# Two graph layers on one core: the group loops written out, and one operand of layer 0's picks read from PSUM

## The chip, the core and the metric

One NeuronCore of one Trainium2 chip runs the whole kernel in one launch. The engines are TensorE (PE, with its weight loads as PEld), VectorE (DVE), ScalarE (ACT), GpSimd (POOL) and SyncE (SP); SP, ACT and POOL also issue DMAs, and 16 DMA engines move the data. The metric is device time in microseconds, lower is better.

## The reference, cut to what matters

```python
# 50000 nodes, 50000 edges (src, dst sorted by dst), D = 128, float32
h  = relu(layernorm(x))
t  = h @ W_node + b_node;  e = edge_attr @ W_edge + b_edge
msgs = rsqrt(out_deg[src]) * rsqrt(in_deg[dst]) * relu(t[src] + e)     # degrees are counts + 1
x  = x + relu(segment_sum(msgs, dst) + relu(t + root) / in_deg)
h  = relu(layernorm(x))
agg = segment_sum((h * norm)[src], dst) * norm                         # norm = max(in_deg, 1) ** -0.5
o  = concat([h, agg], 1) @ weight + bias
x  = x + o / sqrt(sum(o * o, axis=1))
```

## The kernel before

Nodes and edges are padded to 98 groups (GROUPS) of four tiles (T) of 128 rows. Five stages follow one another: (1) counts of senders by one-hot matrices (`one_hots` on DVE, `histogram` on PE); (2) the first layernorm and `t = h @ W_node`, written as rows of 129 numbers (the last is the sender's scale) to table0 in HBM; (3) tables that depend on dst; (4) layer 0; (5) layer 1.

In a layer, POOL gathers the table's rows of each edge's sender, four indirect DMAs of 128 rows for a group (L626). Edges are sorted by receiver, so the sum over the edges of one tile of receivers is a product with 0/1 matrices that DVE makes, the *picks*: `picks` (L859 inside it) compares a row of the numbers 0 to 127 (`iota`) with the receiver of each edge, for two windows of edges always and for a third only if the register `third` asks for it (13 of 98 groups in each layer). PE's `sums` multiplies them with a ring of 32 tiles of messages (L1092). The ring places and `third` are loaded from memory into registers; every other number of a group follows from its index.

In layer 0 a group also needs the edges' product with W_edge (`affine`, L1048), the gathered rows added to it by an identity matmul (L1121), the messages (ACT, L1273), then, from the sums in PSUM: three scales (DVE, L892, `scales`), `q` (ACT, L1251), `v` (DVE, L911), `x1` (DVE, L925), layernorm statistics (L934, L896) and the rows of table1 (ACT, L1283). Sums of a group lie 256 columns apart in a pair of PSUM banks, 2 and 3 or 6 and 7 by turns. Per group the DMAs move the edges, the rows of table0 both in order and gathered, x, x1 out and table1 out: four transfers of 512 rows x 128 and two of 512 rows x 129 float32 numbers, 1.577 MB in all.

Waits between engines are semaphores with running counts. What sets the order of layer 0: sums of group n wait for its picks, for the messages of group n + 3, and for `v` of group n - 2, which frees the pair of banks; POOL's gather of group g waits for the messages of group g - 7. In layer 1 the gathers write straight to the ring, and POOL waits for the sums of group g - 5.

Each engine's group loop goes through `rounds`: 16 steps written out, then a loop on the engine of 10 passes with 8 steps each, then the last 2 groups and the lag written out. In the loop, group numbers, waits' values and addresses are worked out in registers (FUSED_REGOPS and the like in the trace). POOL's loops are written out already. A general path for edges that are not sorted lies behind `If(bad_n > 0)` and doesn't run here.

Of the kernel before, what the change touches and what calls it, by code (L numbers as in the profile page):

```python
# [12 lines left out]
P = 128  # L13
D = 128
NODES = 50000
T = 4
GROUPS = -(-NODES // (P * T))
# [9 lines left out]
U = 8  # L27
# [8 lines left out]
def gnn_kernel(nc: bass.Bass, x, edgeT, srcT, dstT, dst_cur, dst_next, dst_first, group_tile_in, tile_no_in,  # L36
# [22 lines left out]
    with ctx:  # L59
# [146 lines left out]

        def rounds(eng, step, lag):

            full = GROUPS // U
            for i in range(PEEL):  # L210
                for u in range(U):
                    step(i, u)
            with eng.Fori(PEEL, full) as i:
                for u in range(U):
                    step(i, u)
            for s in range(full * U, GROUPS + lag):
                step(s // U, s % U)
# [85 lines left out]
                deg[:, which, :].rearrange("p (h b) -> p b h", b=LOW // P),  # L303
                bank[2 + k][:, 0:TILES].rearrange("p (b h) -> p b h", b=LOW // P), extra, None, op)

        def pair(par):

            return banks[:, (2, 6)[par]:(2, 6)[par] + 2, :].rearrange("p b f -> p (b f)")

        def scale_of(which, n, j):  # L310

# [75 lines left out]
        def general_vector(dve, layer):  # L387
# [11 lines left out]
            if layer == 0:  # L399
                after(V.tensor_copy(dst_f[:, :], dst_i[:, :]))  # L400
                split_ids(after, 1, dst_i)

                def receive_step(i, u):
                    g = grp(i, u, 0)
                    if g:
                        one_hots(dve, g, 1)

                rounds(dve, receive_step, 0)
                dve.wait_ge(S["hist_done"], 2 * GROUPS)
                degrees(1, 1, 1.0, ALU.add)  # L410
                degrees(1, 2, 1.0, ALU.max).then_inc(S["deg_sum"], 1)
                dve.wait_ge(S["deg_sum"], 3)
                V.reciprocal(cols[:, :, 0], deg[:, 1, :])
                dve.wait_ge(S["deg_sqrt"], 3)
                V.reciprocal(cols[:, :, 1], dsq[:, 1, :])
                after(V.reciprocal(cols[:, :, 2], dsq[:, 2, :]))
                after(V.tensor_scalar(cols[:, :, :], cols[:, :, :], -1.0, None, ALU.add))
                after(V.memset(flat(gath[:, 0, :, :]), 0.0))
                V.memset(gath[:, 0, :, D:], 1.0)
                rows_of(after, dst_i, dst_i)  # L420
                after(V.tensor_copy(dst_row[:, :], dst_i[:, :]))
            else:
                V.memset(flat(gath[:, 0, :, :]), 0.0)
# [62 lines left out]
        def general_products(pe, layer):  # L486
            w = (W0, D)[layer]
            z = {n: S[f"z{layer}_{n}"] for n in ("idx", "edge", "emm", "tgt", "msg", "same")}

            if layer == 0:  # L490
                def receive_step(i, u):
                    g = grp(i, u, 0)
                    if g:
                        histogram(pe, g, 1)

                rounds(pe, receive_step, 0)

            def tile(k):

                pe.wait_ge(z["idx"], k + 1)  # L500
                if layer == 0:
                    pe.wait_ge(z["edge"], k * 16 + 16)
                    nc.tensor.matmul(bank[7][:, 0:D], ones3[:, :], bias4[:, 1, 0, :], start=True, stop=False)
                    nc.tensor.matmul(bank[7][:, 0:D], z_edge[:, :], we[:, :], start=False, stop=True)
                nc.tensor.transpose(bank[5][:, 0:P], z_node[:, :], ident[:, :]).then_inc(z["emm"], 1)

                if layer == 0:
                    pe.wait_ge(z["msg"], k + 1)
                pe.wait_ge(z["tgt"], k * 5 + 2)
                nc.tensor.matmul(bank[6][:, 0:w], z_same[:, :], z_msg[:, 0:w], start=True,  # L510
                                 stop=True).then_inc(z["same"], 1)

            with pe.Fori(0, TILES) as k:
                tile(k)
            if layer == 0:

                pe.wait_ge(S["z0_reset"], 1)
# [171 lines left out]
        def _(dve):  # L689
# [156 lines left out]
            ins.then_inc(S["rel_used"], 1)  # L846
            dve.wait_ge(S["rel_used"], 1)
            dve.wait_ge(S["tables_rdy"], 2)

            def third_of(n):  # L850

# [1 line left out]

            rel_flat = rel[:, :, :, :].rearrange("p g w j -> p (g w j)")

            def picks(n, third, par, ready):

                def some(first, size):
                    return V.tensor_tensor(  # L859
                        pick[:, par, first:first + size, :],  # L860
                        iota[:, 0:P].unsqueeze(1).to_broadcast([P, size, P]),
                        rel_flat[:, bass.ds(n * (SPAN * T) + first, size)].unsqueeze(2).to_broadcast([P, size, P]),
                        ALU.is_equal)

                some(0, T)
                with dve.If(third > 0):
                    some(2 * T, T)
                some(T, T).then_inc(ready, 1)
# [10 lines left out]
            def layer0_step(i, u):  # L879
# [7 lines left out]
                if now:  # L887
                    n, slot, r = now

                    dve.wait_ge(S["seg_done"], n + 1)  # L890
                    found = pair(slot % 2).rearrange("p (j f) -> p j f", j=T)[:, :, D:WM]
                    V.tensor_scalar(scales[:, bass.ds(n * T, T), :], found, 1.0, None,  # L892
                                    ALU.add).then_inc(S["l_scale"], 1)
                if last:
                    for j in range(T):
                        ins = V.bn_aggr(mv[:, mslot, j, :], bnst[:, mslot % 2, j, :])  # L896
# [2 lines left out]
                if p:  # L899
                    third = third_of(p[0])  # L900

                    need(dve, S["seg_done"], p[0] - 1)
                    picks(p[0], third, p[1] % 2, S["pick_rdy"])
                if last:
                    dve.wait_ge(S["l_sd"], m + 1)
                    V.reciprocal(rstd1[:, at], sd[:, mslot, :]).then_inc(S["l_rs"], 1)
                if now:
                    dve.wait_ge(S["q_rdy"], n + 1)
                    dve.wait_ge(S["l_scale"], n + 1)
                    for j in range(T):  # L910
                        ins = V.scalar_tensor_tensor(v[:, j, :], pair(slot % 2)[:, j * 256:j * 256 + D],  # L911
                                                     scale_of(1, n, j), q[:, slot % 2, j, :],
                                                     ALU.mult, ALU.add)
                    ins.then_inc(S["v_rdy"], 1)
# [25 lines left out]
            def layer1_step(i, u):  # L940
# [11 lines left out]
                if n:  # L952
                    n, slot, r = n
                    third = third_of(n)

                    need(dve, S["o_seg"], n - 1)
                    picks(n, third, slot % 2, S["o_pick"])
                n = grp(i, u, 2)
                if n:
                    n, slot, r = n  # L960
# [43 lines left out]
        def _(pe):  # L1004
# [79 lines left out]

                return pe.value_load(wide[0:1, bass.ds(n, 1)], min_val=0, max_val=1)

            def sums(layer, place, third, par, out, done):

                w, apart = ((WM, 256), (D, D))[layer]

                def add(j, k):
                    return mm(out[:, j * apart:j * apart + w], pick[:, par, k * T + j, :],  # L1092
                              ring_flat[:, k * w:][:, bass.ds(place[j], w)],
                              start=k == 0 and j * apart % 512 == 0, stop=True, skip_group_check=True)

                for j in range(T):
                    add(j, 0)
# [7 lines left out]
            def layer0_step(i, u):  # L1105
# [17 lines left out]
                if n:  # L1123
# [6 lines left out]
                    else:  # L1130
                        pe.wait_ge(S["msg_rdy"], n + REACH)
                    need(pe, S["v_rdy"], n - 1)
                    sums(0, place, third, slot % 2, pair(slot % 2), S["seg_done"])


            pe.wait_ge(S["tables_rdy"], 2)
# [8 lines left out]
            def layer1_step(i, u):  # L1145
# [29 lines left out]
                if m:  # L1175
# [13 lines left out]
                        pe.wait_ge(S["o_again"], i + (u + REACH - 2) // 8 + 1)  # L1189

                    need(pe, S["o_agg"], n - 1)
                    sums(1, place, third, slot % 2, bank[4 + slot % 2], S["o_seg"])


            pe.wait_ge(S["v_rdy"], GROUPS)
# [215 lines left out]
```

## Time and profile before

| | |
|---|---|
| median of 3 runs | 1530.5 us (1528.68 to 1531.53) |
| profiled execution | 1530.37 us; its span from the first to the last instruction 1528.3 us |
| busy share of the span | PE 84%, PEld 68%, DVE 76%, ACT 60%, POOL 64% |
| mean granted TensorE clock | 0.948 of full speed |
| layer 0 | first scales at 398.8 us, last at 968.6 us |
| layer 1 | first gather at 981.0 us, end of the span at 1528.3 us |

A row of the timeline gives the start in us, the us it took, engine, line, operation and tiles, how many were merged (x4), and in brackets the idle time of the engine before it with what ended it. "issue" is time in which the engine waited for nothing that the profile shows.

### The profile page before, as it was taken

Reading aid. Unit: us, or ns where it says so; the run is one execution under the profiler, and the core shown is the slowest. Engines: PE = TensorE matmul, PEld = TensorE weight load, DVE = VectorE, ACT = ScalarE, POOL = GpSimd, SP = SyncE. Lnnn points to the kernel's source line nnn. Section 1 sums busy time; section 2 is a strip of 40 time slices with the busy share of each in tenths; the row PEclk is TensorE's granted clock in tenths of the full one; section 3 lists DMA queues with packets and bytes.
Section 4 is the critical chain, followed back from the end, with each engine's and each line's share of the span. In section 5 each row is a group of like instructions: output and inputs, shape, how many; then the busy total and the mean of one; then the engine's idle time right before and its main releaser. Section 6 shows DMA issues by size and latency. Waiting matters only on the chain.

```text
span 1528.3 us, 41081 instructions
## 1 busy us (share of the span) xinstructions
PE 1283.5 (84%) x8866; PEld 1037.9 (68%) x8867; DVE 1165.6 (76%) x4329; ACT 922.4 (60%) x3289; POOL 983.4 (64%) x1278
## 2 busy tenths in 40 slices
PE   7999699994988777877768778179998998988987
PEld 4555577772766555655556556179988888888987
DVE  7777767668588777787778778448887788778887
ACT  0000477771577766676667667446776677677776
POOL 0000699996777777766667660277777777777771
PEclk9999799997999999998999999579999999999999
DMA  4000498883799888988889887415555555555553
GB/s 119 0 0 0 140 287 281 281 261 108 226 306 278 267 263 262 285 262 248 247 269 276 247 247 236 158 51 148 160 150 149 147 153 146 146 149 144 156 146 109
DMA packets 267774, 286.92 MB, mean 188 GB/s; under 512 B 27227, under 2 KB 179654, under 8 KB 267658
## 3 DMA queue, kind: packets, MB, share of 16 engines
q1 hardware_dynamic: 148490, 131.12, 29.4%
q10 hardware_dynamic: 94080, 102.99, 19.5%
q0 software_dynamic: 25088, 51.63, 14.0%
q14 instruction: 87, 0.71, 0.2%
q8 instruction: 29, 0.48, 0.1%
HBM read 182.66 MB, written 102.96 MB: 187 GB/s over the span
## 4 chain that ended last, share of the span: by engine, by line
PE 28%; DVE 22%; POOL 20%; issue 20%; DVEq 4%; DMA 3%; ACT 1%; ACTq 1%; SPq 0%; POOLq 0%
POOL ring L626 12%; PE bank L292 9%; POOL h L644 8%; PE bank L1048 7%; PE bank L1092 7%; DVE v L911 5%; DVE bnst L934 4%; DVE x L925 4%; DMA ring<-table,src_use 3%; DVE pick L859 2%; DVEq L852 1%; PE bank L1170 1%; DVE mv L896 1%; PE bank L1172 1%; DVE scales L892 1%
## 5 line engine op out<-in xcount | busy, mean ns | idle before, releaser
L1092 PE MATMUL bank<-ring,pick 128*128 x3344 | 443.8, 289 | 181.1 <-DVE v L911 115.2
L1092 PEld LDWEIGHTS bank<-ring,pick 128*128 128x128 f32 x3344 | 413.9, 200 | 264.5 <-issue 263.9
L626 POOL DMA_INDIRECT ring<-table,src_use x392 | 397.9, 1015 | 184.0 <-issue 174.8
L626 POOL DMA_INDIRECT gath<-table,src_use x392 | 400.7, 1022 | 165.6 <-issue 119.6
L859 DVE TENSOR_TENSOR pick<-iota,rel 128x512 f32<-128x512 f32 x418 | 270.1, 690 | 195.4 <-PE bank L1092 144.6
L644 POOL TENSOR_SCALAR h<-xb,rs,nb 128x128 f32<-128x128 f32 x392 | 173.1, 454 | 164.9 <-DVE nb L762 164.8
L1251 ACT ACTIVATE q<-ya,scales 128x128 f32<-128x128 f32 x392 | 125.4, 390 | 168.9 <-DVE scales L892 166.3
L1311 ACT ACTIVATE agg<-bank,scales 128x128 f32<-128x128 f32 x392 | 112.1, 368 | 153.4 <-PE bank L1092 152.7
L1283 ACT ACTIVATE h<-x,bi,sc 128x128 f32<-128x128 f32 x392 | 161.4, 493 | 0.6 <-ACT h L1283 0.5
L1048 PE MATMUL bank<-w,hT 128*128 128x128 f32 x784 | 155.5, 280 | 7.1 <-issue 4.9
L1048 PE MATMUL bank<-w,aT 128*128 128x128 f32 x784 | 151.6, 275 | 0.0
L292 PE MATMUL bank<-high_hot,low_hot 128*128 128x196 bf16 x784 | 144.8, 355 | 1.9 <-DVE high_hot L281 1.9
L1048 PEld LDWEIGHTS bank<-w,hT 128*128 128x128 f32 x784 | 118.8, 192 | 14.5 <-issue 10.6
L292 PEld LDWEIGHTS bank<-high_hot,low_hot 128*128 128x128 bf16 x784 | 83.4, 118 | 63.6 <-DVE high_hot L281 31.2
L1048 PEld LDWEIGHTS bank<-w,aT 128*128 128x128 f32 x784 | 119.0, 192 | 0.0
L1048 PE MATMUL bank<-we,edge 128*128 128x128 f32 x784 | 117.1, 294 | 0.0
L1338 ACT ACTIVATE junk<-x 128x128 f32<-128x128 f32 x392 | 114.9, 296 | 2.3 <-DVE x L947 2.3
L1273 ACT ACTIVATE ring<-bank,gath 128x128 f32<-128x128 f32 x418 | 115.7, 356 | 0.0
L1048 PEld LDWEIGHTS bank<-we,edge 128*128 128x128 f32 x784 | 98.3, 197 | 23.8 <-issue 23.8
L1048 PE MATMUL bank<-wn,hT 128*128 128x128 f32 x784 | 114.4, 289 | 0.0
L989 DVE SCALAR_TENSOR_TENSOR x<-x,inv,xb 128x128 f32<-128x128 f32 x392 | 111.7, 348 | 3.4
L1048 PEld LDWEIGHTS bank<-wn,hT 128*128 128x128 f32 x784 | 95.7, 192 | 22.4 <-issue 22.4
(121 smaller groups left out, 2007.6 us busy)
## 6 DMA issues: line engine op xcount, KB each, us to landing
xb<-in_x SPq DMA_DIRECT2D x196, 256.0 KB, 4.5
table<-ya ACTq DMA_DIRECT2D x98, 258.0 KB, 3.7
ya<-table SPq DMA_DIRECT2D x98, 258.0 KB, 4.0
edge<-in_edgeT SPq DMA_DIRECT2D x98, 256.0 KB
x_dram<-x ACTq DMA_DIRECT2D x98, 256.0 KB, 2.9
table<-h ACTq DMA_DIRECT2D x98, 256.0 KB
xb<-x_dram SPq DMA_DIRECT2D x98, 256.0 KB
out<-x ACTq DMA_DIRECT2D x98, 256.0 KB
```

The lines of the kernel that those rows point to most:

```text
L292: ins = nc.tensor.matmul(bank[2 + k][:, half * HIGH:(half + 1) * HIGH], low_hot[:, slot % 2, half * P:(half + 1) * P, j], high_hot[:, slot ...
L626: pool.indirect_dma_start(out=dst, out_offset=None, in_=table, in_offset=bass.IndirectOffsetOnAxis(ap=col, axis=0)).then_inc(landed, 16)
L644: ins = G.tensor_scalar(h[:, slot, j, :], xb[:, g % 8, j, :], rs[:, slot, j:j + 1], nb[:, slot, j:j + 1], ALU.mult, ALU.add)
L859: return V.tensor_tensor(pick[:, par, first:first + size, :], iota[:, 0:P].unsqueeze(1).to_broadcast([P, size, P]), rel_flat[:, bass.ds(n ...
L989: ins = V.scalar_tensor_tensor(x1[:, slot, j, :], x1[:, slot, j, :], inv[:, slot, j:j + 1], xb[:, eighth(u, 7), j, :], ALU.mult, ALU.add)
L1048: ins = mm(out_bank[:, j * D:(j + 1) * D], rows[:, j * P:(j + 1) * P], w, start=b is None and j == 0 and w is pairs[0][1], stop=True, skip ...
L1092: return mm(out[:, j * apart:j * apart + w], pick[:, par, k * T + j, :], ring_flat[:, k * w:][:, bass.ds(place[j], w)], start=k == 0 and j ...
L1251: ins = A(q[:, slot % 2, j, :], ya[:, slot, j, 0:D], ACT.Relu, scale=scale_of(0, n, j))
L1273: ins = A(msgs[:, place, 0:D], edge_bank(slot)[:, j * D:(j + 1) * D], ACT.Relu, scale=gath[:, eighth(u, 1), j, D:D + 1])
L1283: ins = A(h[:, slot, j, :], x1[:, slot, j, :], ACT.Relu, bias=bi1[:, slot, j:j + 1], scale=sc1[:, slot, j:j + 1])
L1311: ins = A(agg[:, slot % 2, j, :], bank[4 + slot % 2][:, j * D:(j + 1) * D], ACT.Copy, scale=scale_of(2, n, j))
L1338: ins = A(junk[:, j, :], x1[:, slot, j, :], ACT.Square, accum_out=ss[:, slot, j:j + 1])
```

## The change

`rounds` now writes out all GROUPS + lag steps, for every engine and every stage; the old form stays as `looped` for the general path alone. In layer 0 the sums of two tiles share a bank, 131 columns apart (`sums_out`), so that the first bank of each pair has its last 128 columns free; DVE copies `iota` there twice, once before layer 0, and layer 0's picks take that PSUM copy as their first operand. `rel`, the other operand, stays in SBUF, and layer 1's picks keep both operands in SBUF. As the sums now lie in two banks, the scales are taken by two DVE instructions in place of one.

```diff
         def rounds(eng, step, lag):
 
+            for s in range(GROUPS + lag):
+                step(s // U, s % U)
+
+        def looped(eng, step, lag):
+
             full = GROUPS // U
...
-        def pair(par):
-
-            return banks[:, (2, 6)[par]:(2, 6)[par] + 2, :].rearrange("p b f -> p (b f)")
+        def sum_bank(par, half):
+
+            return bank[(2, 6)[par] + half]
+
+        iota_at = 3 * P
+
+        def sums_out(layer, par, j):
+
+            if layer == 0:
+                return sum_bank(par, j // 2)[:, j % 2 * WM:j % 2 * WM + WM]
+            return bank[4 + par][:, j * D:(j + 1) * D]
...
+            for par in range(2):
+                link(V.tensor_copy(sum_bank(par, 0)[:, iota_at:iota_at + P], iota[:, 0:P]))
...
-            def picks(n, third, par, ready):
+            def picks(n, third, par, count, ready):
 
                 def some(first, size):
                     return V.tensor_tensor(
                         pick[:, par, first:first + size, :],
-                        iota[:, 0:P].unsqueeze(1).to_broadcast([P, size, P]),
+                        count.unsqueeze(1).to_broadcast([P, size, P]),
...
-                    found = pair(slot % 2).rearrange("p (j f) -> p j f", j=T)[:, :, D:WM]
-                    V.tensor_scalar(scales[:, bass.ds(n * T, T), :], found, 1.0, None,
-                                    ALU.add).then_inc(S["l_scale"], 1)
+                    for half in range(2):
+                        found = sum_bank(slot % 2, half)[:, 0:2 * WM].rearrange("p (j f) -> p j f", j=2)[:, :, D:]
+                        ins = V.tensor_scalar(scales[:, bass.ds(n * T + 2 * half, 2), :], found, 1.0, None,
+                                              ALU.add)
+                    ins.then_inc(S["l_scale"], 1)
...
-                    picks(p[0], third, p[1] % 2, S["pick_rdy"])
+                    picks(p[0], third, p[1] % 2, sum_bank(p[1] % 2, 0)[:, iota_at:iota_at + P], S["pick_rdy"])
...
-                        ins = V.scalar_tensor_tensor(v[:, j, :], pair(slot % 2)[:, j * 256:j * 256 + D],
+                        ins = V.scalar_tensor_tensor(v[:, j, :], sums_out(0, slot % 2, j)[:, 0:D],
...
-                    picks(n, third, slot % 2, S["o_pick"])
+                    picks(n, third, slot % 2, iota[:, 0:P], S["o_pick"])
...
-                w, apart = ((WM, 256), (D, D))[layer]
+                w, in_bank = ((WM, 2), (D, 4))[layer]
 
                 def add(j, k):
-                    return mm(out[:, j * apart:j * apart + w], pick[:, par, k * T + j, :],
+                    return mm(sums_out(layer, par, j), pick[:, par, k * T + j, :],
                               ring_flat[:, k * w:][:, bass.ds(place[j], w)],
-                              start=k == 0 and j * apart % 512 == 0, stop=True, skip_group_check=True)
+                              start=k == 0 and j % in_bank == 0, stop=True, skip_group_check=True)
```

## Rows read from the trace of the kernel before

**Rows 1.** The page, granted TensorE clock in 40 slices of the span.
```profile
PEclk9999799997999999998999999579999999999999
```
**Rows 2.** Stretches of layer 0 and layer 1: busy time, clock, DMA share, GB/s.
```profile
420.00:450.00 30.00, 27.15 (x176) 20.56 (x176) 27.77 (x120) 24.55 (x85) 23.04 (x23) 1.00 0.97 310
455.00:923.00 468.00, 363.61 (x2163) 271.53 (x2162) 356.86 (x1552) 323.58 (x1108) 326.83 (x321) 0.93 0.87 263
...
981.00:1528.00 547.00, 482.58 (x4024) 459.42 (x4024) 423.26 (x1091) 371.50 (x1581) 397.89 (x392) 0.97 0.51 142
```
**Rows 3.** The chain that ended last, longest pieces: start us, us, what.
```profile
10.80 141.99 PE bank L292 x768
...
501.40 3.02 issue
...
891.64 3.11 issue
```
**Rows 4.** Line L892, the scales of layer 0: count, ns, first and last start.
```profile
L892 DVE TENSOR_SCALAR scales<-bank x98: 170/171/172, 398.8 to 968.6; 128x12 f32 x80, 128x12 f32<-128x12 f32 x18
...
  PE bank L1092: 14.5, 1
```
**Rows 5.** Timeline of DVE in the steps written out.
```profile
424.47 0.17 DVE L892 TENSOR_SCALAR scales<-bank 128x12 f32<-128x12 f32 x1
...
429.21 0.17 DVE L892 TENSOR_SCALAR scales<-bank 128x12 f32<-128x12 f32 x1
```
**Rows 6.** Timeline of DVE around a jump back of its loop.
```profile
504.76 0.17 DVE L892 TENSOR_SCALAR scales<-bank 128x12 f32 x1 [3.36 <-issue]
...
507.32 1.36 DVE L859 TENSOR_TENSOR pick<-iota,rel 128x512 f32<-128x512 f32 x2 [2.10 <-issue]
...
511.80 0.17 DVE L892 TENSOR_SCALAR scales<-bank 128x12 f32 x1 [0.17 <-DVE bnst L934]
```
**Rows 7.** Timeline of PE around the same jump.
```profile
510.03 3.86 PE L1092 MATMUL bank<-ring,pick 128*128 x16 [5.45 <-DVE v L911]
```
**Rows 8.** Stretches before and after the same jump; columns as in rows 2.
```profile
484.50:500.40 15.90, 13.25 (x82) 9.48 (x81) 13.32 (x56) 12.14 (x42) 12.26 (x12) 1.00 0.95 289
...
507.40:514.00 6.60, 3.97 (x17) 3.66 (x17) 5.78 (x22) 3.76 (x15) 5.08 (x6) 0.58 0.80 224
```
**Rows 9.** Timeline of POOL: a gather as it mostly is, and a longer one.
```profile
403.62 0.95 POOL L626 DMA_INDIRECT gath<-table,src_use  x1 [0.30 <-issue]
404.87 1.33 POOL L626 DMA_INDIRECT gath<-table,src_use  x1 [0.30 <-issue]
```
**Rows 10.** Timeline of DVE beside them.
```profile
404.09 1.29 DVE L859 TENSOR_TENSOR pick<-iota,rel 128x512 f32<-128x512 f32 x2 [0.19 <-issue]
```
**Rows 11.** Timeline of all engines in layer 1: an addition with a PSUM operand beside a gather.
```profile
1019.57 0.68 DVE L947 TENSOR_TENSOR x<-bank,b_rows 128x512 f32<-128x512 f32 x1
...
1019.66 0.95 POOL L626 DMA_INDIRECT ring<-table,src_use  x1 [0.30 <-issue]
```
**Rows 12.** Groups of POOL, 403 to 575 us: busy us, mean ns, idle us before.
```profile
L626 POOL DMA_INDIRECT gath<-table,src_use x131 | 133.7, 1021 | 40.0 <-issue 37.2 <-DMA gath<-table,src_use 1.8 <-ACT ring L1273 0.9
```
**Rows 13.** All gathers of layer 0: ns min/median/max, first and last start.
```profile
L626 POOL DMA_INDIRECT gath<-table,src_use x392: 942/947/3062, 359.7 to 915.2; - x196
```
**Rows 14.** Groups of POOL, 985 to 1490 us (layer 1).
```profile
L626 POOL DMA_INDIRECT ring<-table,src_use x383 | 388.2, 1014 | 116.8 <-issue 107.6 <-DMA ring<-table,src_use 6.4 <-PE bank L1092 2.7
```
**Rows 15.** The page, groups of instructions: the picks of both layers.
```profile
L859 DVE TENSOR_TENSOR pick<-iota,rel 128x512 f32<-128x512 f32 x418 | 270.1, 690 | 195.4 <-PE bank L1092 144.6 <-issue 50.7
```
**Rows 16.** Timeline of DVE in stage 1, two groups one after the other.
```profile
20.97 0.69 DVE L281 TENSOR_TENSOR low_hot<-count,digits 128x1024 bf16<-128x1024 f16 x1 [0.25 <-PE bank L292]
...
22.39 0.69 DVE L281 TENSOR_TENSOR low_hot<-count,digits 128x1024 bf16<-128x1024 f16 x1 [0.26 <-PE bank L292]
```
**Rows 17.** The page, queues: packets, MB, share of the 16 engines.
```profile
q14 instruction: 87, 0.71, 0.2%
```
**Rows 18.** The page, DMA issues of the edges: KB each.
```profile
edge<-in_edgeT SPq DMA_DIRECT2D x98, 256.0 KB
```

More of the change, by code:

```diff
@@ L406, in receive_step @@
                         one_hots(dve, g, 1)
-                rounds(dve, receive_step, 0)
+                looped(dve, receive_step, 0)
                 dve.wait_ge(S["hist_done"], 2 * GROUPS)
@@ L494, in receive_step @@
                         histogram(pe, g, 1)
-                rounds(pe, receive_step, 0)
+                looped(pe, receive_step, 0)
             def tile(k):
@@ L1085, in third_of, with sums @@
                 return pe.value_load(wide[0:1, bass.ds(n, 1)], min_val=0, max_val=1)
-            def sums(layer, place, third, par, out, done):
-                w, apart = ((WM, 256), (D, D))[layer]
+            def sums(layer, place, third, par, done):
+                w, in_bank = ((WM, 2), (D, 4))[layer]
                 def add(j, k):
-                    return mm(out[:, j * apart:j * apart + w], pick[:, par, k * T + j, :],
+                    return mm(sums_out(layer, par, j), pick[:, par, k * T + j, :],
                               ring_flat[:, k * w:][:, bass.ds(place[j], w)],
-                              start=k == 0 and j * apart % 512 == 0, stop=True, skip_group_check=True)
+                              start=k == 0 and j % in_bank == 0, stop=True, skip_group_check=True)
                 for j in range(T):
@@ L1132, in layer0_step @@
                     need(pe, S["v_rdy"], n - 1)
-                    sums(0, place, third, slot % 2, pair(slot % 2), S["seg_done"])
+                    sums(0, place, third, slot % 2, S["seg_done"])
             pe.wait_ge(S["tables_rdy"], 2)
@@ L1191, in layer1_step @@
                     need(pe, S["o_agg"], n - 1)
-                    sums(1, place, third, slot % 2, bank[4 + slot % 2], S["o_seg"])
+                    sums(1, place, third, slot % 2, S["o_seg"])
             pe.wait_ge(S["v_rdy"], GROUPS)
```

## The prediction

> **What bounds the kernel now.** I read the stretches of the span first, then the chain that ended last, then the timelines of DVE, PE and POOL at the places which the chain names, and the groups of POOL last.
>
> Layer 0 is where the change can matter. From the first scales to the last it takes 569.8 us for 97 steps, 5.87 us a group [rows 4]. In the stretch of its loops no engine is full: of 468 us PE is busy 364, DVE 357, ACT 324, POOL 327, and the DMA engines 0.87 [rows 2]. So a wait sets the pace, and the chain names it: a piece of "issue" of about 3 us comes back nine times, from 501.40 to 891.64 us [rows 3], so every 48.8 us. That is one pass of the loops, eight groups at 6.10 us. The reader sees one such place in [rows 6 to 8]: DVE starts the scales 3.36 us late and its next picks another 2.10 us late, both for "issue" and no semaphore, and PE waits 5.45 us for the `v` that follows. Just after, the TensorE clock is granted at 0.58 of full speed over 6.6 us, between its levels of 1.2 and 2.4 GHz, where it had stood at 1.00; the span's slices show the same dips from a distance [rows 1]. Without the jump, two scales written out are 4.74 us apart [rows 5].
>
> POOL has a limit of its own. A gather takes 0.95 us and 0.30 of issue, 1.25 us, so 5.00 us a group; but some are longer [rows 9]. The long one starts 0.78 us after a pair of picks does and so inside them [rows 10]. In the early part of layer 0, where POOL hardly waits for others, 131 gathers take 133.7 + 40.0 us, 1.326 each or 5.30 a group [rows 12]. In layer 1 it is 388.2 + 116.8 over 383 gathers, 1.319 each or 5.27 a group, and hardly any of the idle part has a releaser [rows 14]: POOL bounds layer 1 throughout.
>
> The third limit is the DMA engines. A group of layer 0 moves 1.577 MB (six transfers like the 256 KB of the edges [rows 18], two of them with 129 columns for 128). At their busiest, 0.97 over 30 us, the engines moved 310 GB/s, 5.09 us a group [rows 2]; just before a jump they were 0.95 busy at 289 GB/s [rows 8].
>
> **The change, part by part.** *Loops written out, layer 0.* The jumps back go, with the slow clock behind them, and so does the register work that makes a looped step longer. On the engines alone a group would come down to 4.74 us [rows 5]. The second scales instruction costs nothing to 0.17 us (its own duration, no cover) [rows 4]; I take half, 0.09, since small DVE instructions overlap in part, and get 4.83. The 13 groups with a third window cost more and lie partly in the written-out start. That alone would be 97 x 4.83 = 469 us, 101 us less than now. But POOL and the DMA engines are not that fast.
>
> *Picks from PSUM.* As an instruction, a pick with one operand in PSUM should cost what it costs now: an addition of the same 128 x 512 shape with a PSUM operand takes 0.68 us [rows 11], the picks 690 ns [rows 15]. Bounds are minus 0.01 us and plus 0.17 a pick, as if a whole small instruction were added to it [rows 4]; I take zero, from the row of the same shape. The table of the Trainium skill (VectorE: DVE Perf Modes, section on the TRN2 errata) charges 62 cycles more for a PSUM source than for an SBUF one; that would be an estimated 0.13 us a group, or 2 us in all over the fifteen groups or so where DVE sets the pace. The rows differ from it.
>
> What the edit can do is shorten the gathers. In rows 11 a gather starts 0.09 us into that addition and takes 0.95 us all the same, where the one inside a pick with both operands in SBUF took 1.33 [rows 9, 10]. So I expect the picks to stop holding the gathers; `x1` (L925), with both operands in SBUF, can still hold one. I take 0.03 us a group for it between 0 and the present 0.30, as there is one such instruction for two picks and it starts after them: POOL's limit goes from 5.30 to 5.03 us.
>
> *DMA.* With POOL at 5.03 and the other engines at 4.83, a group every 5.03 us would need 314 GB/s, more than any stretch of layer 0 shows. So the DMA engines become the bound, and this gives back a part. Bounds: 310 GB/s [rows 2], and 296, which is 289 at 0.95 [rows 8] raised to 0.97; 5.09 to 5.33 us. I take 303, the middle, 5.20 us. The Trainium skill (DMA: Bandwidth & Descriptors, "Where 436 GB/s comes from") puts the HBM's limit for one core at about 358 GB/s; by that figure an estimated 4.4 us would do for a group, the DMA engines would not bind, and the time would be rival A's. The 0.97 busy share at 310 GB/s speaks against it here.
>
> *Sum for layer 0*: 97 x 5.20 = 504.4 against 569.8, 65.4 us less. The last six groups or so have no gathers beside them and go at 4.83: 6 x 0.37 = 2.2 less. The straight code is fetched once through, over the same DMA engines. One instruction queue moved 0.71 MB before, a part of it again and again [rows 17]; if that grows by two to three times, it is 0.7 to 1.4 MB, 2 to 5 us at 303 GB/s over the whole span, of which I count 2 in layer 0.
>
> *Two copies of iota* before layer 0: at most two such additions, 1.4 us. They are hidden, since DVE waits 14.5 us for PE's first sums anyway [rows 4]; without that cover they would cost 1.4.
>
> *Stage 1.* 98 groups take 141.99 us, 1.449 each [rows 3], and steps written out 1.42 [rows 16]: 98 x 0.025, about 2.3 us less, on the path. *Stage 2* is POOL's layernorm, written out already: nothing. *Layer 1*: POOL's 5.27 a group stays, because its picks stay in SBUF and POOL's loop had no jumps; what the others gain there is hidden behind POOL, and would be a saving only if the gathers were faster. Zero, with 6 us either way for gathers that meet the picks a little more or less often.
>
> *131 columns apart*: the same number of matmuls of the same size. Nothing in the trace has an odd start in a bank. Between nothing and PE's present lead of 5.20 - 4.83 us a group this is hidden; I take nothing.
>
> Total: 1530.4 - 65.4 - 2.2 + 2 - 2.3 = 1462 us. The profiled execution (1530.37) stands at the median of the runs (1530.5), so this holds for both.
>
> **The rivals.**
> A. The DMA engines don't bind, POOL does. The last gather starts at 359.7 + 2.1 (the long first one [rows 13]) + 391 x 1.257 = 853 us in place of 915; some five groups at 4.83 and a few us follow, so the last scales come at about 880, 88 us earlier, with stage 1 90: 1440. For it: the early groups ran at 4.74 with DMAs at 0.97. Against: that part drew on gathers made ahead.
> B. The PSUM operand changes nothing for the gathers: POOL at 5.30, 97 x 5.30 = 514, 56 less, in all 1473. For it: rows 9 to 11 are single cases of a hold that need not be due to the operand's place. Against: layer 1's additions run beside gathers in every group, and the longer gathers keep to the picks.
> C. Without pauses the three queues crowd each other and the rate stays at the 289 GB/s of rows 8: 5.46 a group, 530, 40 less: 1490.
> D. Fetching straight code stalls DVE as a jump does, 3.36 us, and as often as every four groups: 4.83 + 0.84 = 5.67, 550, 20 less: 1510. Against: the written-out groups of rows 5 have no such gap.
> E. Slower. Layer 1's picks stay in SBUF, and without register work between them DVE could fall into a rhythm in which each group's picks meet the start of two gathers rather than fewer. A hold is 0.38 us in rows 9; it loses 0.27 a group now (5.27 - 5.00). From 0.27 + 68 / 98 = 0.96 us a group on, so two and a half such holds, all of layer 0's gain is gone; at four it is 1.52 and 1530 - 68 + 122 = 1584. Against: two picks last 1.29 us, about one gather's period, so one hold is the rule.
> F. Gains and losses meet within 3 us of now: only if C and D come together.
>
> **How the numbers follow.** Forecast 0.60 (its own range 1451 to 1474 by 5.09 and 5.33 us), A 0.14, B 0.08, C 0.11, D 0.03, E 0.02, F 0.02. The range from 1440 to 1482 holds the forecast, B, nearly half of A and a part of C; some 0.2 is left out. A change within 0.2%, 3 us, could not be told from none. Faster: forecast, A, B, C, D, 0.96; same: F, 0.02; slower: E, 0.02.
>
> **What would show it.** No "issue" of 3 us at every eighth group and a granted clock near 1.00 in layer 0; gathers of layer 0 at about 0.955 us in the mean, those of layer 1 still at 1.014; a DMA share of 0.95 or more at 296 to 310 GB/s over the middle of layer 0, scales 5.2 us apart, the last some 500 us after the first; layer 1's length within 6 us. It would be wrong if DVE or PE idle at "issue" in straight code, if a load that is now early comes late, or if layer 1's gathers grow.

## The result, and the profile after

The changed kernel takes 1433.9 us (median of 4 runs, 1430.65 to 1435.68) against 1531.0 for the kernel before in the same comparison: a ratio of 0.9365, interval 0.9344 to 0.9385. The prediction was 1462 us with a range from 1440 to 1482. The direction was right; the size was not, and the time lies below the range.

Of the profiled spans, 1528.3 and 1431.4 us, the difference of 96.9 us falls apart like this:

| stretch | before | after | difference | predicted |
|---|---|---|---|---|
| start to first scales of layer 0 | 398.8 | 395.6 | -3.2 | -2.3 |
| first to last scales of layer 0 | 569.8 | 485.1 | -84.7 | -65.6 |
| last scales to first gather of layer 1 | 12.4 | 12.3 | -0.1 | 0 |
| first gather of layer 1 to the end | 547.3 | 538.4 | -8.9 | 0 |

The first and the last scales are in this row of line L908 (L892 before). It holds 196 instructions in place of the 98 of [rows 4], of 160 ns in place of 171.

```profile
L908 DVE TENSOR_SCALAR scales<-bank x196: 152/160/167, 395.6 to 880.7; 128x6 f32<-128x6 f32 x196
```

So 97 groups take 485.1 us, 5.00 each. The gathers are further apart, (855.5 - 355.3) / 391 = 1.279 us or 5.12 a group; the scales begin 40 us behind the first gather and end 25 behind the last, so they use up a part of that lead. The stalls are gone: in the longest pieces of the chain that ended last (start us, us, what) the "issue" of 3 us that came back every 48.8 us [rows 3] no longer stands in layer 0. Early on the chain runs over PE's sums, later over the landing of gathered rows.

```profile
10.85 136.99 PE bank L297 x768
...
434.30 2.96 PE bank L1109 x24
480.36 2.96 PE bank L1109 x24
...
661.88 6.06 DMA gath<-table,src_use
671.90 5.17 DMA gath<-table,src_use
...
722.63 5.25 DMA gath<-table,src_use
```

In the slices of the profile's page only one dip of the clock stood inside layer 0's loops (the 8 in [rows 1]); between 394 and 859 us there is none now. A stretch of 300 us of layer 0 (columns as in [rows 2]) has the granted clock at 0.99, where the loops of the kernel before had 0.93 [rows 2]. DVE is almost full in it, 281 of 300 us, and the DMA engines stand at a share of 0.99 with 319 GB/s, more than the 310 of [rows 2]:

```profile
PEclk9999799999699999999999997699999999999999
```
```profile
460.00:760.00 300.00, 266.33 (x1653) 198.85 (x1652) 281.32 (x1285) 255.55 (x871) 228.69 (x235) 0.99 0.99 319
```

What waits there is in the list of waits of 400 to 850 us (us in total, times, longest). PE's wait for gathered rows to land is what is new; in the kernel before PE waited for `v`, as in [rows 7], 93.0 us in the same stretch and 11.8 now.

```profile
PEld bank L1138 <- DMA gath<-table,src_use: 37.8, 38, 2.6
PE bank L1138 <- DMA gath<-table,src_use: 30.6, 32, 2.4
```

A gather is held by a pick no more. In the timelines of DVE and POOL below, the gathers at 526.78 and 530.52 us start inside a pair of picks and take 0.94 us, where the one that starts inside picks in [rows 9, 10] takes 1.33. (One that is under way when the picks start, like the first of [rows 9], was not held before either.) The gather at 533.02 us, 0.09 us after `x1` (L942, both operands in SBUF) began, takes 1.41. The scales of two groups without a third window are 529.83 - 525.07 = 4.76 us apart.

```profile
525.07 0.23 DVE L908 TENSOR_SCALAR scales<-bank 128x6 f32<-128x6 f32 x2
...
525.73 1.29 DVE L874 TENSOR_TENSOR pick<-bank,rel 128x512 f32<-128x512 f32 x2
...
529.83 0.23 DVE L908 TENSOR_SCALAR scales<-bank 128x6 f32<-128x6 f32 x2
...
530.48 1.29 DVE L874 TENSOR_TENSOR pick<-bank,rel 128x512 f32<-128x512 f32 x2
...
532.93 0.68 DVE L942 SCALAR_TENSOR_TENSOR x<-v,xb 128x512 f32<-128x512 f32 x1
```
```profile
526.78 0.94 POOL L639 DMA_INDIRECT gath<-table,src_use  x1 [0.30 <-issue]
...
530.52 0.94 POOL L639 DMA_INDIRECT gath<-table,src_use  x1 [0.30 <-DMA gath<-table,src_use]
...
533.02 1.41 POOL L639 DMA_INDIRECT gath<-table,src_use  x1 [0.30 <-issue]
```

The groups of POOL, 403 to 575 us and then layer 1, answer to [rows 12] and [rows 14] (busy us, mean ns, idle us before): 974 ns for 1021 in layer 0, and in layer 1, whose picks were not changed, 991 for 1014.

```profile
L639 POOL DMA_INDIRECT gath<-table,src_use x135 | 131.5, 974 | 41.1 <-issue 35.7 <-DMA gath<-table,src_use 3.0 <-ACT ring L1290 2.4
```
```profile
L639 POOL DMA_INDIRECT ring<-table,src_use x383 | 379.5, 991 | 116.8 <-issue 105.8 <-DMA ring<-table,src_use 6.1 <-PE bank L1109 4.9
```

From the profile's page: the picks with an operand in PSUM and those from SBUF [rows 15], and the instruction queues [rows 17].

```profile
L874 DVE TENSOR_TENSOR pick<-iota,rel 128x512 f32<-128x512 f32 x209 | 135.0, 690 | 112.5 <-PE bank L1109 103.5
...
L874 DVE TENSOR_TENSOR pick<-bank,rel 128x512 f32<-128x512 f32 x209 | 134.0, 686 | 21.0 <-issue 11.3
```
```profile
q8 instruction: 104, 1.70, 0.5%
q14 instruction: 105, 0.86, 0.2%
```

### The profile page after: what moved, and what is told of

Its sections match the earlier page's. It is cut to its first block, busy times and chain, and to the rows that moved or that the text cites. A ratio compares the mean times of both kernels' runs of the same rounds, so it can differ in the third digit from the quotient of the medians.

```text
span 1431.4 us, 35788 instructions
## 1 busy us (share of the span) xinstructions
PE 1257.8 (88%) x8866; PEld 1027.9 (72%) x8866; DVE 1169.2 (82%) x4428; ACT 908.7 (63%) x3289; POOL 954.4 (67%) x1278
## 4 chain that ended last, share of the span: by engine, by line
PE 31%; POOL 28%; issue 15%; DVE 13%; DMA 9%; ACT 3%; DVEq 0%; ACTq 0%; SPq 0%; POOLq 0%
POOL ring L639 13%; PE bank L297 10%; PE bank L1109 9%; POOL h L657 8%; PE bank L1065 8%; POOL gath L639 7%; DMA gath<-table,src_use 5%; DMA ring<-table,src_use 4%; DVE v L928 3%; DVE pick L874 2%; DVE bnst L951 2%; DVE x L942 1%; PE bank L1187 1%; PE bank L1189 1%; PE bank L1046 1%
## 5 line engine op out<-in xcount | busy, mean ns | idle before, releaser
L1109 PEld LDWEIGHTS bank<-ring,pick 128*128 128x128 f32 x3344 | 402.7, 195 | 162.7 <-issue 162.1
L1109 PE MATMUL bank<-ring,pick 128*128 x3344 | 428.1, 283 | 87.5 <-DMA ring<-table,src_use 33.2
L639 POOL DMA_INDIRECT ring<-table,src_use x392 | 388.6, 991 | 155.8 <-issue 144.8
L639 POOL DMA_INDIRECT gath<-table,src_use x392 | 382.0, 974 | 128.3 <-issue 118.6
L874 DVE TENSOR_TENSOR pick<-iota,rel 128x512 f32<-128x512 f32 x209 | 135.0, 690 | 112.5 <-PE bank L1109 103.5
L874 DVE TENSOR_TENSOR pick<-bank,rel 128x512 f32<-128x512 f32 x209 | 134.0, 686 | 21.0 <-issue 11.3
L297 PE MATMUL bank<-high_hot,low_hot 128*128 128x196 bf16 x784 | 139.8, 355 | 1.9 <-DVE high_hot L286 1.9
L1138 PE MATMUL bank<-gath,ident 128*128 128x512 f32 x196 | 107.5, 631 | 32.5 <-DMA gath<-table,src_use 32.1
```

The source lines that it names most:

```text
L297: ins = nc.tensor.matmul(bank[2 + k][:, half * HIGH:(half + 1) * HIGH], low_hot[:, slot % 2, half * P:(half + 1) * P, j], high_hot[:, slot ...
L639: pool.indirect_dma_start(out=dst, out_offset=None, in_=table, in_offset=bass.IndirectOffsetOnAxis(ap=col, axis=0)).then_inc(landed, 16)
L874: return V.tensor_tensor(pick[:, par, first:first + size, :], count.unsqueeze(1).to_broadcast([P, size, P]), rel_flat[:, bass.ds(n * (SPAN ...
L1109: return mm(sums_out(layer, par, j), pick[:, par, k * T + j, :], ring_flat[:, k * w:][:, bass.ds(place[j], w)], start=k == 0 and j % in_ba ...
```

## Experiments

Ratios are against the kernel before on the same chip, where its median was 1530.5 to 1534.3 us; between kernels of different comparisons a few microseconds mean nothing. "Layer 0" is from the first to the last scales of the profiled execution.

**The two halves of the change, each alone.** First, all loops written out and sums packed, but layer 0's picks from SBUF as before:

```diff
-                    picks(p[0], third, p[1] % 2, sum_bank(p[1] % 2, 0)[:, iota_at:iota_at + P], S["pick_rdy"])
+                    picks(p[0], third, p[1] % 2, iota[:, 0:P], S["pick_rdy"])
```

> Loops written out, but layer 0's picks read iota from SBUF as before. Theory P (POOL's gathers set layer 0's pace, and picks with two SBUF operands hold them): the gathers of layer 0 go back from 0.974 to about 1.02 us, its scales come 5.15 to 5.2 us apart, first to last 500 us in place of 485; 1448 to 1455 us in all. Theory D (the DMA engines are the bound at 319 GB/s): the gathers grow but hide behind the DMAs, the first to last scales stay at 485, 1434 us within 4.

Measured: 1457.55 us, ratio 0.9529 (0.9495 to 0.9563); layer 0 takes 506.7 us, 21.6 more than with picks from PSUM. That is what theory P said, a little more than its ranges. The gathers are as long again as in the kernel before (1031 and 1021 ns):

```profile
L639 POOL DMA_INDIRECT gath<-table,src_use x130 | 134.1, 1031 | 39.6 <-issue 37.5 <-DMA gath<-table,src_use 1.5 <-ACT ring L1290 0.6
```

One gather with its idle time is (134.1 + 39.6) / 130 = 1.336 us here and (131.5 + 41.1) / 135 = 1.279 in the changed kernel: 0.23 us a group, 97 x 0.23 = 22 us. In straight code the picks from PSUM are worth what POOL's gathers lose by holds, so POOL set the pace of both versions for most of layer 0. The timelines show the holds one by one: between 403 and 850 us, 70 of the 93 gathers that start inside a pick from SBUF take 1.0 to 1.42 us, and of the 100 that start inside a pick from PSUM none takes more than 0.95. Were the DMA engines the bound, the two kernels would take the same time.

Second, the picks from PSUM and the packed sums, with all loops kept:

```diff
         def rounds(eng, step, lag):
 
-            for s in range(GROUPS + lag):
-                step(s // U, s % U)
-
-        def looped(eng, step, lag):
-
             full = GROUPS // U
```

> The loops as before, only layer 0's picks from PSUM (with the packed sums and the scales in two instructions). Both theories: the jumps back set the pace, so it gains little although the gathers shorten to 0.975 us: 1524 to 1531 us. If the shorter gathers were worth much by themselves: 1510 us or less. The gathers of layer 1, whose picks are untouched, stay at 1.015 us if it is the writing out that shortened them, and go to 0.99 if that was something else in the change.

Measured: 1496.18 us, ratio 0.9784 (0.9748 to 0.9821). That is 28 us below what both theories gave and inside the alternative, 1510 us or less if the shorter gathers were worth much by themselves; the next two kernels show that it was something else. Layer 1's gathers stay at 1010 ns. Layer 0 takes 537.1 us, and the stalls of [rows 6] are gone although the loops are there. This kernel's VectorE goes through the same passes of eight groups with its scales 5.6 to 6.0 us apart and no gap above 0.26 us ahead of them, and with half the packets on the instruction queue of [rows 17]:

```profile
492.72 0.32 DVE L903 TENSOR_SCALAR scales<-bank 128x6 f32 x2 [0.15 <-DVE bnst L946]
498.73 0.32 DVE L903 TENSOR_SCALAR scales<-bank 128x6 f32 x2 [0.26 <-DVE bnst L946]
504.36 0.31 DVE L903 TENSOR_SCALAR scales<-bank 128x6 f32 x2 [0.16 <-DVE bnst L946]
510.03 0.32 DVE L903 TENSOR_SCALAR scales<-bank 128x6 f32 x2
```
```profile
q14 instruction: 42, 0.34, 0.1%
```

**Is it where the loop lies?** The kernel before, with nothing of the change, but with small additions ahead of layer 0's loop on VectorE, 24 of them in one version and 88 in the other, so that the loop stands that many instructions later in the program:

```diff
+            for k in range(24):
+                V.tensor_scalar(badrow[0:1, 1, k:k + 1], dsq[0:1, 1, k:k + 1], 1.0, None, ALU.add)
```

> The kernel before with 24 additions of one number to one number on VectorE put ahead of layer 0's loop (some 24 x 0.06 = 1.5 us, beside other work), so that the same loop lies 24 instructions later in the program; nothing in it is changed. Theory 'place': the stalls of 3.36 and 2.10 us at each jump back came from where the loop's body lies in the blocks in which instructions are fetched; they go or shrink, as in the kernel with the loops kept and picks from PSUM: layer 0 from 570 us to 535 to 550, instruction packets on VectorE's queue from 87 to 45 to 70, time 1497 to 1512 us. Rival 'content': it was the picks from PSUM and the packed sums that took the stalls away (shorter holds let the loop refill in time): stalls stay, 87 packets, 1529 to 1534 us. 24 may by chance be a place as bad as the old one, so the next kernel tries another.

> As the kernel with 24 additions, with 88 of them (some 88 x 0.06 = 5 us, partly on the path into layer 0). Theory 'place': layer 0 takes another length again than with none and with 24, with instruction packets and stalls of DVE going up and down together; 1500 to 1535 us. Rival 'content': both padded kernels stand within 5 us of 1531 and show the same stalls at each jump back.

Measured: with 24 additions 1490.75 us, ratio 0.971 (0.969 to 0.973), layer 0 529.1 us, both below the ranges of the theory "place"; with 88 additions 1530.53 us, ratio 0.9982 (0.9968 to 0.9997), layer 0 567.0 us. Around one of the jumps back the timelines of DVE read, first with 24 and then with 88 additions:

```profile
502.32 0.17 DVE L895 TENSOR_SCALAR scales<-bank 128x12 f32 x1 [0.25 <-DVE bnst L937]
...
507.89 0.17 DVE L895 TENSOR_SCALAR scales<-bank 128x12 f32 x1 [0.16 <-DVE bnst L937]
```
```profile
506.35 0.17 DVE L895 TENSOR_SCALAR scales<-bank 128x12 f32 x1 [4.41 <-issue]
```

and the instruction queue, again with 24 and then with 88:

```profile
q14 instruction: 43, 0.34, 0.1%
```
```profile
q14 instruction: 88, 0.72, 0.2%
```

So some 40 of the 97 us (layer 0 from 569.8 to 529.1) were no property of looping. They hang on where the loop's code stands: an edit that does no work that matters moves it and takes the stalls, half the packets and the dips of the clock away; a longer edit of the same kind does not. A mere shift in time does not explain it, as the first scales come at 398.8, 399.6 and 400.0 us with none, 24 and 88. The stretch with 24 additions, granted clock 1.00:

```profile
460.00:760.00 300.00, 243.83 (x1502) 176.97 (x1502) 250.06 (x1091) 228.10 (x781) 230.23 (x228) 1.00 0.94 288
```

That the packets are blocks of code fetched anew at each pass is a reading that fits all four looped kernels; no trace here shows a block's bounds. The theory "place" holds; that the picks from PSUM took the stalls away falls, since the kernel with 24 additions has none. Beside the well-placed loop the picks from PSUM bring nothing: 1490.75 against 1496.18 us, layer 0 529.1 against 537.1, each at one place only. There VectorE sets the pace, and the second scales instruction costs it 0.32 - 0.17 = 0.15 us a step, uncovered: some 12 us over 80 looped steps by this row, 8 measured.

**Whose loop?** Two versions of the changed kernel: VectorE's loop of layer 0 alone put back, and all loops of TensorE and SyncE put back.

```diff
-            rounds(dve, layer0_step, LAG + 2)
+            looped(dve, layer0_step, LAG + 2)
```

> The changed kernel with one loop put back: VectorE's of layer 0 (two passes of eight groups written out, ten passes in a loop); all other loops stay written out, the picks read PSUM. Theory 'VectorE's registers': with the loops kept VectorE stood 0.54 to 0.91 us before each pick while it computed addresses and asked for the third window, and that alone stretched the group from 5.0 to 5.64 us; layer 0 from 485 to 520 to 537 us, time 1468 to 1490 us (more if the jump falls badly in the fetch blocks, which the instruction packets would show). Rival 'TensorE's registers': it was TensorE's looped step (98 us of issue ahead of its sums' loads in 300 us) that set the pace; then putting VectorE's loop back costs little, 1434 to 1445 us.

```diff
-            rounds(pe, layer0_step, LAG)
+            looped(pe, layer0_step, LAG)
...
-            rounds(sp, load_layer0, 4)
+            looped(sp, load_layer0, 4)
```

> The changed kernel with all loops of TensorE and SyncE put back, and those of VectorE, ScalarE and GpSimd left written out. Theory 'VectorE's registers': little changes in layer 0, 485 to 495 us, and the time is 1434 to 1450 us (the histogram stage may take its 2 to 5 us back). Rival 'TensorE's registers': layer 0 goes to 520 to 537 us and the time to 1468 to 1496 us.

Measured: VectorE's one loop costs 49 us, 1482.72 (0.9685, 0.9657 to 0.9713), layer 0 534.1; the loops of TensorE and SyncE cost nothing, 1433.40 (0.9365, 0.9339 to 0.9392), layer 0 486.9. In the timeline of the first, VectorE stands at "issue" ahead of its picks, with no semaphore named, and its scales are 5.44 us apart in this pair, 5.51 in the mean (4.76 and 5.00 in the changed kernel):

```profile
601.77 0.32 DVE L908 TENSOR_SCALAR scales<-bank 128x6 f32 x2
...
603.02 1.29 DVE L874 TENSOR_TENSOR pick<-bank,rel 128x512 f32<-128x512 f32 x2 [0.65 <-issue]
...
607.21 0.32 DVE L908 TENSOR_SCALAR scales<-bank 128x6 f32 x2 [0.15 <-DVE bnst L951]
...
608.37 1.29 DVE L874 TENSOR_TENSOR pick<-bank,rel 128x512 f32<-128x512 f32 x2 [0.55 <-issue]
```

In that kernel's list of waits, 460 to 760 us, TensorE has a longer wait of "issue" than VectorE's picks. It is not the cause: TensorE is in straight code there, and the version with TensorE looped takes no longer.

```profile
PEld bank L1109 <- issue: 107.1, 54, 2.6
...
PE bank L1109 <- DVE v L928: 57.8, 50, 1.8
DVE pick L874 <- issue: 32.4, 49, 1.0
```

**Are the DMA engines full?** The changed kernel with one more load of 256 KB for each group of layer 0, into tiles that nobody reads (one load for even groups, four of 64 KB for odd ones):

```diff
+                    need(sp, S[f"more{n % 2}"], 16 * (1, 4)[n % 2] * (n // 2))
+                    if n % 2 == 0:
+                        sp.dma_start(junk[:, :, :], rows4(x, n)).then_inc(S["more0"], 16)
+                    else:
+                        for j, spare in enumerate((z_edge, z_node, z_same, z_dup)):
+                            sp.dma_start(spare[:, :], x[n * (T * P) + j * P:n * (T * P) + j * P + P, :]).then_inc(
+                                S["more1"], 16)
```

> The changed kernel with one more load of 256 KB for each group of layer 0 into spare tiles, 1.839 MB a group in place of 1.577. It measures what the DMA engines can do. Theory D (bound already, 319 GB/s): 5.76 us a group, layer 0 74 us longer, about 1508 us. Theory P: there is room to spare; with a ceiling of 333 GB/s (the highest 20 us of the changed kernel) 5.52 us a group, +50 us, 1484; with 350 GB/s 5.25, +25, 1459; at 368 or more no change, 1434.

Measured: 1448.83 us (2 runs, 1447.17 to 1450.49), ratio 0.9466 (0.9422 to 0.9509); layer 0 takes 501.8 us, 16.7 more, for a sixth more data.

```profile
460.00:760.00 300.00, 262.22 (x1589) 192.36 (x1587) 270.09 (x1224) 246.07 (x834) 228.15 (x236) 0.98 1.08 357
```

So 319 GB/s was no ceiling, nor is a share of 0.99: 357 GB/s is reached, at a share of 1.08. It isn't free either. The gathers keep their pace (974 ns early in layer 0, the last at 851.5 us), but TensorE now waits for the edges, which it did not in the changed kernel; 400 to 850 us:

```profile
PEld bank L1067 <- DMA edge<-in_edgeT: 42.0, 44, 2.1
```

The edges share SyncE's queue with the extra loads, so this fits a limit near 357 GB/s and also a queue that grew too long; no run tells the two apart. The Trainium skill (DMA: Bandwidth & Descriptors, "Where 436 GB/s comes from") has about 358 GB/s for one core's share of the HBM; this row's 357 lies at it, and no run asked for more.

**What still holds gathers.** `x1` in layer 0 from PSUM (`v` written in place, two instructions for `x1`, and TensorE's sums wait for `x1` in place of `v`), then layer 1's picks from PSUM (its products keep to bank 2, so that bank 3 is free, and wait for one group more), then both:

```diff
-                        ins = V.scalar_tensor_tensor(v[:, j, :], sums_out(0, slot % 2, j)[:, 0:D],
+                        ins = V.scalar_tensor_tensor(sums_out(0, slot % 2, j)[:, 0:D], sums_out(0, slot % 2, j)[:, 0:D],
...
-                    V.scalar_tensor_tensor(x1[:, slot, :, :], v[:, :, :], 0.0, xb[:, slot, :, :],
-                                           ALU.max, ALU.add).then_inc(S["x1_rdy"], 1)
...
+                        ins = V.scalar_tensor_tensor(x1[:, slot, two, :], vp, 0.0, xb[:, slot, two, :],
+                                                     ALU.max, ALU.add)
...
-                    need(pe, S["v_rdy"], n - 1)
+                    need(pe, S["x1_rdy"], n - 1)
```

> The changed kernel, and layer 0's v is left in the sums' own PSUM columns, so that x1 has one operand in PSUM too (two instructions in place of one; PE waits for x1 where it waited for v). Theory P: the last holds of layer 0's gathers go (8.9 us over 328 gathers), they take 0.945 us, and layer 0 shortens by 5 to 9 us: 1425 to 1429 us. Theory D: gathers shorten and nothing else does: 1434 us within 3. If PE's later start costs more than that: above 1437.

```diff
-                    picks(n, third, slot % 2, iota[:, 0:P], S["o_pick"])
+                    picks(n, third, slot % 2, bank[3][:, 0:P], S["o_pick"])
...
+            link(V.tensor_copy(bank[3][:, 0:P], iota[:, 0:P]))
...
-                    need(pe, S["o_sum"], n - 1)
-                    affine(bank[2 + slot % 2], None, [(hT[:, slot % 2, :], w1[:, 0, :]),
+                    need(pe, S["o_sum"], n)
+                    affine(bank[2], None, [(hT[:, slot % 2, :], w1[:, 0, :]),
```

> The changed kernel with layer 1's picks reading the row of numbers from PSUM too. Theory 'holds': in layer 1 of the changed kernel 63 gathers out of some 390 were held beside a pick (0.18 us a group); with picks from PSUM none is, gathers take 950 ns in the mean in place of 991, the pitch falls from 5.185 to 5.00 to 5.03 us a group, layer 1 from 538 to 520 to 524 us, time 1416 to 1420 us. Rival 'no gain': what a hold takes is given back by the wait for table rows or for room, the pitch stays at 5.15 to 5.19, 1431 to 1436 us.

> The changed kernel with the picks of both layers and layer 0's residual sum (x1, its v operand) all read from PSUM, so that no VectorE operation of the two loops reads two operands from SBUF without one in PSUM beside the gathers. Theory 'holds': the sum of the two single changes, -2.4 us (as measured) in layer 0 and -14 to -18 in layer 1: 1411 to 1418 us; gathers 947 to 955 ns in both layers. Rival 'no gain in layer 1': 1428 to 1434 us.

Measured, groups of POOL in layer 0 with `x1` from PSUM and in layer 1 with its picks from PSUM:

```profile
L639 POOL DMA_INDIRECT gath<-table,src_use x138 | 130.4, 945 | 42.1 <-issue 36.9 <-DMA gath<-table,src_use 3.7 <-ACT ring L1294 1.5
```
```profile
L639 POOL DMA_INDIRECT ring<-table,src_use x386 | 367.7, 953 | 117.7 <-issue 106.7 <-PE bank L1110 6.4 <-DMA ring<-table,src_use 4.6
```

`x1` from PSUM: the gathers lose their last holds (974 to 945 ns), and the time hardly moves: 1432.93 us (0.9363, 0.9326 to 0.94), layer 0 482.7. The expected 5 to 9 us did not come. That is the number of theory D, but not for its reason, as the DMA engines have room. VectorE is then busy 285.55 of the 300 us from 460 on, and TensorE waits for `x1` and no longer for gathered rows, so the pace has passed to VectorE's part; whether by its work or because the sums now wait for `x1`, which comes after `v`, was not taken apart. From the list of waits, 400 to 850 us:

```profile
PE bank L1113 <- DVE x L945: 37.7, 68, 1.4
```

Layer 1's picks from PSUM: 1419.12 us (0.9251, 0.9234 to 0.9269), as "holds" said: 392 gathers at 953 in place of 991 ns are 14.9 us, and the span fell by 14.6. Both: 1416.01 us (0.923, 0.9215 to 0.9244), the best version that was run.

Last, both with every loop but VectorE's of layer 0 put back (the diff is that of the loops above):

> The version with both layers' picks and layer 0's residual sum read from PSUM, and with one loop alone written out: VectorE's of layer 0; all other loops, layer 1's too, are kept as before. Theory 'VectorE in layer 0 alone': layer 0 is again some 485 us and layer 1's pitch 5.03 to 5.08 us, since neither needs more than VectorE's written steps and gathers without holds; time 1415 to 1425 us (2 to 5 us above the version with all loops written out, for the histogram stage). Rival 'VectorE's looped layer 1': the loop of layer 1 costs what layer 0's did, 0.3 to 0.6 us a group: 1445 to 1475 us.

Measured: 1427.44 us, ratio 0.9327 (0.9308 to 0.9346). Layer 0 takes 491.3 us against 484.9, and the first scales come 1.3 us later. Layer 1 keeps its gathers at 954 ns with its loop kept, so the rival falls; the expected 1415 to 1425 was a little low. Of the straight code, one loop of one engine carries the most.

## Why the prediction was wrong, by its steps

*The step that failed* is the DMA term of layer 0: "the DMA engines become the bound", 5.20 us a group. It took the busiest stretch of the kernel before, 0.97 at 310 GB/s [rows 2], for a capacity. It was no more than what that kernel asked for: the changed kernel moved 319 and the one with the extra load 357 GB/s. Measured were 5.00 us a group, so that layer 0 fell by 84.7 and not by 65.6; this is 19.1 of the 29.0 us of span by which the forecast missed. The prediction cited the 358 GB/s of the Trainium skill (DMA: Bandwidth & Descriptors, "Where 436 GB/s comes from") and set it aside for the busy share; the share was the poorer witness. (The lower bound of the rate, 289 raised from 0.95 to 0.97, is 295 and not 296; nothing hangs on it.)

*What came in its place* is rival A, to which the prediction gave 0.14: POOL. Its last gather was put at 853 us and the last scales at about 880; measured are 855.5 and 880.7. That it fits so well is in part luck: the gathers were 1.279 us apart and not 1.257, 8.6 us over 391 of them, and the first came 4.4 us sooner than was put, at 355.3. Where picks from SBUF slow POOL, layer 0 takes 21.6 us more; where `x1` frees it further, VectorE is next. All gathers of layer 0 in the changed kernel:

```profile
L639 POOL DMA_INDIRECT gath<-table,src_use x392: 940/944/1807, 355.3 to 855.5; - x196
```

*Gathers freed by the operand in PSUM*: right. Expected were about 0.955 us in the mean; measured are 974 ns, because `x1` holds more than the 0.03 us a group that was taken: (974 - 945) x 4 = 0.12. The version with `x1` from PSUM shows that this costs 2.4 us in layer 0 and no more.

*The pick's own price*, nothing: 686 ns from PSUM, 690 from SBUF. The 62 cycles that the Trainium skill (VectorE: DVE Perf Modes, on the TRN2 errata) adds for a PSUM source do not show in this operation, which has one source in PSUM and one in SBUF.

*The engines alone at 4.83 us*: a little high. Steps in straight code are 4.76 us apart in the rows above, with the second scales in them: two take 0.23 us against 0.17 for one, 0.06 where 0.09 was taken.

*Loops written out*: the jumps went and the clock came back as predicted, but the cause given, the jump as such, was not the cause. Of the 84.7 us of layer 0, 40.7 are the end of an unlucky place (569.8 to 529.1), which 24 additions give as well; then 22.4 are straight code with picks from SBUF (to 506.7), and 21.6 the picks from PSUM on top (to 485.1). The gains do not add in another order: beside a well-placed loop, picks from PSUM bring nothing (1496.18 against 1490.75 us), as VectorE's looped step, not POOL, sets the pace then. The sum did not depend on this, since it went from one measured pace to another.

*Layer 1*: zero with 6 us either way; measured -8.9. The gathers lost less to picks: (1014 - 991) x 392 = 9.0 us. As many start inside a pick as before, 102 and then 101 of 383, but 57 of them take more than 1.0 us and not 74: on the whole they start later in it. It is the mechanism that the prediction named, outside the bound that it set. Rival E, the same rhythm turned for the worse, did not come. Over layer 1, with its picks from SBUF, the gathers took 1010 to 1018 ns in the mean in the four versions with VectorE's loop there, and 991 to 999 in the six with it written out; why they start later beside straight code was not taken apart.

*Stage 1*: -2.3 predicted, -5.0 measured in the chain's piece of the histogram (141.99 [rows 3] to 136.99), of which -3.2 is left at the first scales. *Fetching*: the instruction queue that the prediction named moved 0.86 MB in place of 0.71, the other (q8) 1.70 in place of 0.48. Together that is 1.37 MB more, within the 0.7 to 1.4 that was allowed; the 2 us counted for it cannot be seen.

## What to carry to other kernels

A transfer rate seen at a high busy share is a capacity only if something was waiting for it: add a transfer that nobody needs, and see whether the rate rises. Before a gain is put down to writing loops out, move the loop by a few idle instructions; a stall at each jump back may belong to its place, and cost 40 us here. Two of the four places tried had the stall. Ask of each pair of limits which is the larger in each version: a shorter gather was worth nothing while VectorE's looped step was longer, and 24 us once it was not (1457.55 to 1433.9).

## What the runs showed of the hardware that was not expected

The share of the 16 DMA engines can stand above 1 (1.08 at 357 GB/s), so it is not a fraction of capacity. Twenty-four idle instructions changed a kernel by 2.8% (1534.3 to 1490.75 us). VectorE operations on 128x512 numbers lengthen a gather of POOL that starts inside them while both operands lie in SBUF (1.41 us beside `x1` for 0.94; 70 of 93 gathers inside picks) and not while one lies in PSUM (none of 100).
